# Attention in an adaptive-norm transformer block: products and sums of two key blocks issued as one run behind every even block's scores

**Profile.** One profiled execution on the slowest core, in us unless ns is written; L12 is line 12 of the kernel. 1 busy time (PEld: TensorE's weight loads), 2 busy tenths in 40 slices (PEclk: granted clock), 3 DMA queues, 4 the chain that ended last, 5 costly groups with the idle time before them and its releaser, 6 DMA issues. The chain is left out here.

```text
span 1843.7 us, 30577 instructions
## 1 busy us (share of the span) xinstructions
PE 1726.9 (94%) x9562; PEld 1199.3 (65%) x9562; DVE 1207.4 (65%) x2664; ACT 864.7 (47%) x1646; POOL 841.3 (46%) x836
## 2 busy tenths in 40 slices
PE   7999999979999999999999869999999999999986
PEld 6787787745555555555555437777777777777765
DVE  6736678567777777777777444656666666666664
ACT  2322232245555555555555434545454545454553
POOL 3100000044444544444454335666666666665675
PEclk9989999979999999999999989999999999999998
DMA  7557655555555555455453343020202020202000
GB/s 278 194 173 235 219 196 176 197 110 137 126 141 120 132 137 137 113 128 125 112 122 86 97 99 96 12 86 13 87 12 86 12 83 16 80 18 74 1 23 23
DMA packets 156317, 198.83 MB, mean 108 GB/s; under 512 B 14195, under 2 KB 80755, under 8 KB 155647
## 3 DMA queue, kind: packets, MB, share of 16 engines
q1 hardware_dynamic: 155646, 196.48, 37.5%
q10 hardware_dynamic: 512, 0.53, 0.1%
HBM read 117.78 MB, written 78.66 MB: 107 GB/s over the span
## 5 line engine op out<-in xcount | busy, mean ns | idle before, releaser
L1305 ACT ACTIVATE probsT<-ps_st 128x512 f32<-128x512 f32 (+3 forms) x768 | 336.6, 492 | 279.5 <-PE ps_st L1168 235.0
L1727 PE MATMUL bank<-h_part,guT 128*128 128x512 f32 x1408 | 396.8, 405 | 42.4 <-ACT acc L1805 13.3
L1920 DVE SCALAR_TENSOR_TENSOR acc<-bank,gsc,acc 128x512 f32<-128x512 f32 x352 | 263.8, 750 | 210.1 <-ACT acc L1805 134.1
L1727 PEld LDWEIGHTS bank<-h_part,guT 128*128 128x128 f32 x1408 | 268.7, 193 | 118.0 <-DVE acc L1920 22.9
L1736 PE MATMUL ps_y<-dnT,act_part 128*128 128x512 f32 x1056 | 305.8, 403 | 13.4 <-POOL act_part L1655 8.3
L187 DVE CUSTOM_DVE_ANT_0 ps_r<-ps_r,lower 128x128 f32<-128x128 f32 (+1 forms) x480 | 224.8, 512 | 114.6 <-PE ps_r L174 110.9
L1662 POOL TENSOR_TENSOR acc<-acc,second 128x512 f32<-128x512 f32 x176 | 231.6, 1322 | 145.4 <-DVE acc L1920 144.2
L1168 PE MATMUL ps_st<-qstack,kstack 98*128 98x512 f32 (+2 forms) x768 | 285.3, 389 | 6.2 <-DMA qstack<-cT 5.0
L1736 PEld LDWEIGHTS ps_y<-dnT,act_part 128*128 128x128 f32 x1056 | 201.3, 193 | 66.3 <-POOL act_part L1655 11.7
L174 PE MATMUL ps_r<-kstack,qstack 96*128 96x512 f32 (+1 forms) x720 | 239.9, 365 | 0.0
L1168 PEld LDWEIGHTS ps_st<-qstack,kstack 98*128 98x128 f32 x768 | 143.8, 190 | 144.2 <-issue 70.2
(11 more groups left out here) (156 smaller groups left out, 2047.2 us busy)
## 6 DMA issues: line engine op xcount, KB each, us to landing
qstack<-q_hi SPq DMA_DIRECT2D x64, 256.0 KB, 4.4
kstack<-k_hi SPq DMA_DIRECT2D x64, 256.0 KB, 5.7
xh<-in_L_attn_x_dram SPq DMA_DIRECT2D x32, 256.0 KB, 4.5
q_hi<-qk_out SPq DMA_DIRECT2D x32, 256.0 KB, 2.2
q_lo<-qk_out SPq DMA_DIRECT2D x32, 256.0 KB, 2.6
k_hi<-qk_out SPq DMA_DIRECT2D x32, 256.0 KB, 2.1
k_lo<-qk_out SPq DMA_DIRECT2D x32, 256.0 KB, 2.4
v_rows<-v_out SPq DMA_DIRECT2D x32, 256.0 KB, 2.0
```

The lines of the kernel that those rows point to most:

```text
L1305: act.activation(probsT[blk % RING][:, h, at:HALF], ps_st[u % RING][:, at:HALF], ACT.Exp).then_inc(exp_done, 1)
L1727: ins = pe.matmul(span.bank(unit)[:], guT[:, g, o:o + P], h_part[y][:, g, :], start=(y == 0), stop=(y == 1))
L1920: dve.scalar_tensor_tensor(out=a, in0=span.bank(unit)[:], scalar=gsc[:, o:o + 1], in1=a, op0=ALU.mult, op1=ALU.add).then_inc(dve_freed, 1)
```

**Timings so far.**

- median of 3 runs: 1845.81 us
- the profiled execution: 1845.5 us, its span 1843.7 us
- busy over the span: PE 94%, DVE 65%, ACT 47%, POOL 46%
- one stretch of a step's length in attention, 804.0 to 846.5 us: busy: PE 42.37, DVE 32.59, ACT 24.85, POOL 20.24 us of 42.50, PE clock 1.00
- PE's waits for ACT's exponentials, 500 to 1080 us: 1.3 us in 5 waits
- exponential on ACT (L1305), mean of one: 492 ns

**Task.**

```python
# x: (4, 1024, 512), 16 heads of width 32; sa, ca, ga, sb, cb, gb come from silu(c) @ wmod
h = layernorm(x) * (1 + ca) + sa
q, k, v = h @ Wq, h @ Wk, h @ Wv                  # split into heads
scores = einsum('bthd,bshd->bhts', q, k) * tril   # masked scores become 0, not -inf
attn = softmax(scores / 1024 ** 0.5)
x = x + ga * (einsum('bhts,bshd->bthd', attn, v) @ Wo)
h = layernorm(x) * (1 + cb) + sb
x = x + gb * rms_normalised(down(silu(gate(h)) * up(h)))   # fp4 weights, unpacked
```

**Change tried.** The products and sums of blocks `blk - 2` and `blk - 1` are issued together behind the scores of every even block, where each block had issued those of block `blk - 2` between its second and third head. Four of the six small results (the two `max` transposes and the two fp32 `behind` products) move to even blocks, which places them directly behind such a run; the two `weight` products stand behind odd blocks 1 and 9. VectorE's read-out of a half moves from behind block 1 (5) to behind block 0 (4), and its inversion steps from blocks 2 and 6 to blocks 1 and 5. `RING` stays 3.

```diff
-            MISC = {1: ("max", 1), 2: ("weight", 1), 5: ("max", 0), 8: ("weight", 0), 9: ("behind", 1), 10: ("behind", 0)}
+            MISC = {0: ("max", 1), 1: ("weight", 1), 6: ("max", 0), 8: ("behind", 1), 9: ("weight", 0), 10: ("behind", 0)}
...
-                        if n < STEPS - 1 and blk == 9:
+                        if n < STEPS - 1 and blk == 8:
                             carry(n, 1)
...
                         if n >= 0:
-                            for h in range(2):
-                                transposed_scores(n, blk, h)
-                                next_unit()
-                            products(NBLK * n + blk - LAG, sums=False)
-                            products(NBLK * n + blk - LAG, sums=True)
-                            for h in range(2, GH):
+                            for h in range(GH):
                                 transposed_scores(n, blk, h)
                                 next_unit()
                         while units:
                             next_unit()
+                        if n >= 0 and blk % 2 == 0:
+
+                            for at in (NBLK * n + blk - 2, NBLK * n + blk - 1):
+                                products(at, sums=False)
+                                products(at, sums=True)
                         if blk in MISC and (n >= 0 if blk < 3 else n < STEPS - 1):
                             misc(n, MISC[blk])
...
-                                if z < 3 and blk == LAG and n >= 1:
+                                if z < 3 and blk == 1 and n >= 1:
                                     finish_sums(n - 1, 1, z)
-                                if z < 3 and blk == SHORT + LAG:
+                                if z < 3 and blk == SHORT + 1:
                                     finish_sums(n, 0, z)
...
-                        if n >= 1 and blk == LAG - 1:
+                        if n >= 1 and blk == 0:
                             read_out(n - 1, 1)
                             read_sums(n - 1, 1)
...
-                        if n >= 0 and blk == SHORT + LAG - 1:
+                        if n >= 0 and blk == SHORT:
                             read_out(n, 0)
                             read_sums(n, 0)
```

More of the change, by code:

```diff
@@ L1395, in _ @@
                                 row_maxima(dve, n + 1, 0, (misc_done, misc_no(n, ("max", 1)) + 1))
-                        if n >= 1 and blk == LAG - 1:
+                        if n >= 1 and blk == 0:
                             read_out(n - 1, 1)
                             read_sums(n - 1, 1)
-                        if n == STEPS - 1 and blk == LAG:
+                        if n == STEPS - 1 and blk == 1:
                             for z in range(3):
                                 finish_sums(n - 1, 1, z)
-                        if n == STEPS - 1 and blk == SHORT + LAG:
+                        if n == STEPS - 1 and blk == SHORT + 1:
                             for z in range(3):
```

**Outcome.** The edit cost 6.7% of the run time.

The changed kernel takes 1968.52 us (median of 4 runs, 1964.43 to 1975.11) where the kernel before, timed beside it, takes 1845.35 us: a ratio of 1.0669, 95% interval 1.0647 to 1.0691. It is 123 us slower; 1885 us were predicted, in a range of 1842 to 1908.

A forecast was written before the change was run, and what follows sets the result against it. TensorE was taken as the limit, busy 42.37 of 42.5 us a step. A gain of about 2.3 against stalls of about 5 loses 2.7 us a step, 40 us in about 15 steps: 1885 us, range 1842 to 1908.

The forecast's parts named there:

- The stalls: TensorE's waits in the rows of eight scores, for VectorE and ScalarE with three banks each way: about 5 us a step.
- 2 in blocks 5 and 6: VectorE begins with the read-out; the last unit's bank comes at about 5.2 us, TensorE is there at 3.3: about 2 us.
- 1.5 to 2 in blocks 1 and 2: Same VectorE chain of read-out and inversion as in blocks 5 and 6, ScalarE's wait within it: 1.5 to 2 us.
- 1.2 in blocks 7 and 8: ScalarE's copy and two transfers behind the `max` transposes delay the first exponential; the fourth score waits about 1.2 us.
- Gain: about 2.3 us a step: On TensorE, fewer switches between score matmuls and fp32 runs, 1.9 us, plus four small results at 0.1 us each.
- six switches fewer: Twelve fp32 runs a step become six; a switch in and out costs about 0.31 us: 1.9 us a step saved.
- The four small results: Small results placed behind a run on TensorE may save 0.1 us each, by estimate.
- The way to the other side: VectorE and ScalarE keep up as the doubled run drains everything, stalls under 1 us a step: about 1822 us; chance faster 0.17.

**Why the prediction was right in kind and wrong in size.**

**Main cause.** Slower was right, and the reason given for it was the main one: the change gathers the fp32 runs, behind which the other engines caught up, into fewer and longer ones, and puts the other engines' extra work at the head of the eight scores that follow. With VectorE's read-out and inversion alone put back to where they were before, the kernel took 1914.1 us in place of 1968.5; with ScalarE's transfers issued a block later as well, 1861.6 (the later issue was not tried alone). These two placements account for 107 of the 123 us, clock included. The last 16 us (ratio to before 1.0091) stay with the order of runs and scores itself.

**The stalls: about right in sum.** The prediction put the waits at about 5 us a step: 2 in blocks 5 and 6, 1.5 to 2 in blocks 1 and 2, 1.2 in blocks 7 and 8. Over fourteen steps TensorE was idle for 60.5 us, 4.3 a step, against 1.8 in all before; in one step 1.7 in blocks 5 and 6, 1.5 in blocks 7 and 8, 1.25 in blocks 1 and 2. In blocks 1 and 2 the engine was wrong: VectorE's read-out and inversion were to set the wait there, with ScalarE's within it, but TensorE waited for ScalarE's exponentials alone.

**The step that failed, first part: a full gain was taken off them.** "Gain: about 2.3 us a step" from six switches fewer. A step at full clock was busy for 42.93 us, where it had been 42.27: 0.7 more instead of 2.3 less, a miss of 3 us a step. By the starts of that step's rows the runs took 0.8 us less, but the scores 1.2 us more. The four small results were to save 0.1 us each, an estimate worked out from no row; the `max` transposes saved nothing, and the `behind` products took 0.2 us more. So a saving exists, and it was sized too high: with maxima over half the columns, which relieves VectorE, the changed order is busy 1.1 us a step less than the old one with the same maxima, the most that any run showed. And in eight scores in a row it is lost again: TensorE asks for a bank every 0.47 us, and a 512-wide maximum takes VectorE about 0.6, an exponential ScalarE about 0.5; banks come free just in time, the weight load waits, and scores start 0.31 to 0.34 us apart rather than 0.23. The matmul row counts that as busy. The idle time of the weight loads of plain scores went from 23.1 to 83.6 us in fourteen steps. The prediction counted only the waits that exceed three banks, and took everything below for free.

**Second part: the clock was left out.** The prediction reckoned in full-rate durations throughout. The granted clock of the fourteen steps fell from 1.00 to 0.93: stretches at 1.2 GHz, in which a 512-wide half of a run took 1.71 us in place of 0.88. One followed 5.5 us in which TensorE, waiting three times, was busy for 3.78, another a single wait of 1.25 us. The clock fell in thirteen of the fourteen steps; the one step with a whole clock took 47.4 us, the mean is 50.3: 2.9 us a step, some 40 us in all, with no term in the sum. The long runs alone are not the reason: with small results ahead of the run and the read-out back in its place, all double runs were there and the clock was 1.00. Which waits bring it down stays open: in every step of the change the two waits in blocks 7 and 8, of 1.2 and 0.3 us, did not. The Trainium skill, TensorE: Matmul & The Clock Gate, section A second HAM failure mode: psum-queue depth-cycling, tells of a kernel whose TensorE idles briefly between groups of matmuls often enough that the clock goes back and forth; the trace agrees, with a clock that falls and rises again in thirteen steps, 0.93 granted, and no wait in these steps above 1.6 us.

Together: 4.3 us idle, 0.7 busy and 2.9 of clock a step make 7.9, as measured (703.94 less 593.87 us over fourteen steps); 2.7 were predicted.

**The way to the other side** (other engines keep up, 1822 us) came nearest with read-out and transfers moved out of the way: 1861.6 us, still slower. That the other engines drain during the longer run was not enough. The Trainium skill, Perfetto Trace Analysis, section Optimization Strategy, says that "the same gap repeating" on the engine that should be saturated can mean too little room for the next tile; the trace of the change agrees in that the same three waits for exponentials come in every step. Whether more room would end them is not shown, as no run changed the number of banks; maxima over half the columns, added to the run with read-out and transfers moved, did not end the waits left there but raised them, for ScalarE, from 10.7 to 19.5 us in fourteen steps.

**What to carry to other kernels.**

Gaps that another engine's slow work hides in can be worth more than the switches they cost: before gathering short foreign runs into long ones, ask for each follower what it does at the head of the uninterrupted row, and how its time for one tile compares with the producer's, ring depth and all. A follower slower per tile than the producer costs something even when no wait shows: compare the starts of the matmuls before and after, and look at the weight loads for what holds them. And where the sum has short waits in every step, give the clock a term too, from the granted clock of a like stretch.

**What the runs showed of the hardware.**

TensorE's clock fell to 1.2 GHz in thirteen of fourteen steps with waits of at most 1.6 us; at a clock of 0.93 in place of 1.00 this was about a third of the loss. Like waits did not lower it every time: blocks 1 to 6 took 23.37 us at 1.00 in one step and 27.35 at 0.81 in another.

Issuing two transfers held ScalarE for 1.2 us, time that no busy row counts and that delays the next exponential.

The kernel before was less bound by TensorE than its busy time says (42.27 of 42.40 us a step): with maxima over half the columns it took 1834.2 us, 11 us less. By their starts the scores of fourteen steps took 301.6 us in place of 309.4, while the idle time of the plain scores' weight loads fell from 23.1 to 14.2: waits of the loads hide in the matmul row.
